# Fewer zero products on TensorE, the k rows filled in pieces, wv's low part on GpSimd, and a new order of calls

## The diff under test

Four things change. `keep_clock` takes a number of columns for one product; 1,792 columns of zero products stand ahead of the first transposes instead of five products of 512, one product of 512 follows them as before, and the two after the second transposes are gone. The memset of k_stack is cut into five pieces by heads (3, 4, 4, 3, 2), two of them ahead of the first power on GpSimd and three behind the second. The low part of wv moves from VectorE to GpSimd. And the calls stand in a new order on every engine, mostly with the same calls in it; the loads of the later batches of x and of wo are issued ahead of the first load of row maxima.

```diff
 # TensorE
-            def keep_clock(count):
+            def keep_clock(columns):
+                bank = claim(score_bank[0])
                 zero = mem[:].rearrange("p c h e -> p (c h e)")
-                for _ in range(count):
-                    pe.matmul(score_bank[0][:], zero[:, 0:P], zero, start=True, stop=True)
+                pe.matmul(bank[:].rearrange("p t n -> p (t n)")[:, 0:columns], zero[:, 0:P], zero[:, 0:columns], start=True, stop=True)
 
             pe.wait_ge(mem_zero, 1)
-            keep_clock(5)
+            for columns in (512, 512, 512, 256):
+                keep_clock(columns)
             transpose_rows(0)
-            keep_clock(1)
-            for part in range(4):
-                project_qk(0, part)
-            for tt in range(TT):
-                project_v(0, tt)
-            for k in range(2):
-                for u in range(2):
-                    hadamard(u, k, False)
+            keep_clock(512)
+            for k in range(0, 4):
+                project_qk(0, k)
+            project_v(0, 0)
+            hadamard(0, 0, False)
+            project_v(0, 1)
+            hadamard(1, 0, False)
+            hadamard(0, 1, False)
             transpose_rows(1)
-            keep_clock(2)
+            hadamard(1, 1, False)
             hadamard(0, 0, True)
             hadamard(1, 0, True)
             hadamard(2, 0, False)
             hadamard(2, 1, False)
             project_v(1, 0)
-            score(0)
             hadamard(0, 1, True)
-            score(1)
+            for k in range(0, 2):
+                score(k)
...
 # GpSimd
+            def fill_k(piece):
+                heads = slice(*((0, 3, 7, 11, 14, 16)[piece:piece + 2]))
+                pool.memset(k_stack[:, heads, :].bitcast(F32), 1.0).then_inc(stack_zero, 1)
+            def wv_low():
+                pool.wait_ge(wqkv_hi_s, 3)
+                pool.tensor_tensor(wqkv_lo[:, 2], wqkv_raw[:, 2], wqkv_hi[:, 2].bitcast(F32), ALU.subtract).then_inc(wv_lo_s, 1)
...
+            for k in range(0, 2):
+                fill_k(k)
             ln_power(0)
-            pool.wait_ge(ln_xn, TT)
-            pool.memset(k_stack[:].bitcast(F32), 1.0).then_inc(stack_zero, 1)
-            pool.memset(zeros[:], 0.0).then_inc(zeros_set, 1)
+            wv_low()
             ln_power(1)
+            for k in range(2, 5):
+                fill_k(k)
             for k in range(0, 2):
                 w2_raw_low(k)
...
 # VectorE
-            for m in range(3):
-                dve.wait_ge(wqkv_hi_s, m + 1)
-                dve.tensor_tensor(wqkv_lo[:, m], wqkv_raw[:, m], wqkv_hi[:, m].bitcast(F32), ALU.subtract).then_inc(wqkv_lo_s, 1)
-                if m == 0:
-                    low_hT(0)
+            wqkv_low(0)
+            low_hT(0)
+            wqkv_low(1)
             ln_statistics(1)
-            for k in range(0, 3):
-                rope_product(0, k)
+            rope_product(0, 0)
+            ln_normalise(1)
+            rope_product(0, 1)
             first_rope_sum(0)
-            ln_normalise(1)
+            rope_product(0, 2)
+            first_low_part(0)
             rope_product(0, 3)
-            first_low_part(0)
             first_rope_sum(1)
...
 # SyncE
-                    sp.wait_ge(stack_zero, 2)
+                    sp.wait_ge(stack_zero, 6)
...
+            late_loads()
             load_max(0)
-            late_loads()
             load_stacks(1, 0)
```

More of the change, by code:

```diff
@@ L322, in _ @@
             load_stacks(3, 0)
-            load_max(5)
+            for k in range(5, 7):
+                load_max(k)
             store(0)
-            load_max(6)
             load_stacks(3, 1)
@@ L543, in _ @@
+            exp_head(24)
             split_hid(2)
-            for k in range(28, 30):
+            exp_head(25)
+            evac_lin(2, 1)
+            for k in range(26, 29):
                 exp_head(k)
             split_max(4)
-            for k in range(30, 32):
-                exp_head(k)
[L549 to L556, removed]
@@ L557, in _ @@
-            split_parts(3, 0)
[L558 to L566, removed]
+            ffn_tanh(3)
+            exp_head(29)
+            ffn_tanh(4)
+            exp_head(30)
+            split_hid(3)
+            exp_head(31)
+            evac_att(1, 1)
+            exp_head(32)
+            evac_hT(3)
@@ L567, in _ @@
+            exp_head(33)
+            ffn_tanh(5)
+            exp_head(34)
+            ffn_tanh(6)
+            split_hid(4)
+            exp_head(35)
+            ffn_tanh(7)
+            for k in range(36, 38):
+                exp_head(k)
+            split_hid(5)
+            exp_head(38)
+            evac_h2T(1)
+            split_parts(3, 0)
             exp_head(39)
             ffn_tanh(8)
-            exp_elu(3)
+            split_hid(6)
             evac_att(2, 0)
+            split_hid(7)
@@ L587, in _ @@
[L587 to L598, removed]
+            exp_elu(3)
+            ffn_tanh(11)
+            exp_head(45)
+            split_hid(10)
+            split_parts(3, 1)
+            ffn_tanh(12)
@@ L599, in _ @@
+            exp_head(46)
+            split_hid(11)
+            split_max(6)
+            exp_head(47)
+            ffn_tanh(13)
+            evac_v(3)
+            evac_att(2, 1)
+            split_hid(12)
+            evac_kfT(3)
+            ffn_tanh(14)
+            for k in range(48, 52):
+                exp_head(k)
             ffn_tanh(15)
@@ L602, in _ @@
             evac_h2T(2)
[L603 to L606, removed]
+            for k in range(54, 56):
+                exp_head(k)
+            split_hid(13)
             evac_att(3, 0)
-            for k in range(16, 18):
-                ffn_tanh(k)
+            evac_lin(3, 0)
+            split_hid(14)
+            ffn_tanh(16)
+            split_hid(15)
             split_max(7)
-            evac_lin(3, 0)
+            ffn_tanh(17)
@@ L612, in _ @@
+            evac_lin(3, 1)
+            exp_head(56)
             ffn_tanh(18)
-            for k in range(16, 18):
-                split_hid(k)
-            for k in range(56, 58):
+            exp_head(57)
+            split_hid(16)
+            for k in range(58, 60):
                 exp_head(k)
-            evac_lin(3, 1)
-            exp_head(58)
+            split_hid(17)
+            exp_head(60)
+            split_hid(18)
+            for k in range(61, 63):
+                exp_head(k)
@@ L645, in _ @@
+            ffn_tanh(28)
+            split_hid(27)
             ffn_tanh(29)
             split_hid(28)
+            ffn_tanh(30)
+            split_hid(29)
+            ffn_tanh(31)
             for k in range(30, 32):
-                ffn_tanh(k)
-            for k in range(29, 32):
                 split_hid(k)
@@ L1111, in _ @@
             ln_normalise(7)
+            ffn_gate(23)
             low_h2T(3)
-            for k in range(23, 25):
-                ffn_gate(k)
+            ffn_gate(24)
             second_residual(2)
@@ L1375, in _ @@
+            project_qk(1, 0)
+            score(4)
+            project_qk(1, 1)
+            for k in range(5, 7):
+                score(k)
+            project_qk(1, 2)
+            score(7)
             transpose_features(0)
-            project_qk(1, 2)
+            project_qk(1, 3)
+            transpose_max(0)
             score(8)
-            transpose_max(0)
-            project_qk(1, 3)
+            memory(0)
             hadamard(2, 0, True)
+            score(9)
             hadamard(2, 1, True)
-            score(9)
+            read_memory(0, 0)
@@ L1408, in _ @@
             transpose_features(1)
-            project_qk(2, 1)
             for k in range(16, 18):
                 score(k)
+            for k in range(8, 10):
+                shifted(k)
+            score(18)
+            shifted(10)
+            score(19)
+            shifted(11)
+            score(20)
+            shifted(12)
+            score(21)
             memory(1)
-            shifted(8)
-            score(18)
-            shifted(9)
-            score(19)
+            shifted(13)
@@ L1433, in _ @@
             project_out(0, 0)
-            for k in range(0, 2):
-                project_v(2, k)
-            score(24)
+            read_memory(1, 0)
+            for k in range(24, 26):
+                score(k)
             for k in range(16, 18):
@@ L1508, in _ @@
[L1508 to L1522 removed]
+            for k in range(2, 4):
+                project_qk(3, k)
+            transpose_rows(5)
+            for k in range(40, 42):
+                score(k)
@@ L1523, in _ @@
+            for k in range(38, 40):
+                shifted(k)
+            for k in range(3, 5):
+                ffn_down(k)
+            for k in range(42, 44):
+                score(k)
+            products_v(2, 0)
+            for k in range(44, 46):
+                score(k)
             for k in range(0, 2):
@@ new lines, in _ @@
+            project_v(3, 0)
+            score(53)
+            for k in range(40, 42):
```

(55 more changed lines are left out.)

549 lines of the change are left out of this document (241 added, 308 removed).

## The computation

```python
# x: (4, 256, 256); 16 heads of 16; W1, W3: (1024, 256); W2: (256, 1024)
def attn(x):
    q, k, v = x @ Wq.T, x @ Wk.T, x @ Wv.T
    q, k = rope(q), rope(k)                       # before the split into heads
    q, k, v = heads(q), heads(k), heads(v)
    kf, qf = elu(k) + 1, elu(q) + 1
    mem = einsum('bhsd,bhse->bhde', kf, v)
    lin = einsum('bhsd,bhde->bhse', qf, mem) / einsum('bhsd,bhd->bhs', qf, kf.sum(2))[..., None]
    att = softmax(q @ k.T / 4) @ v
    g = sigmoid(gate)
    return merge(g * lin + (1 - g) * att) @ Wo.T
def ffn(x):
    return fwht(silu(x @ W1.T) * (x @ W3.T)) @ W2.T
x = x + attn(layernorm(x))
out = x + ffn(layernorm(x))
```

## Where the time went without the edit

| | before |
|---|---|
| time, median of 3 runs | 187.79 us (186.99 to 188.68) |
| profiled execution | 186.57 us, span 184.8 us |
| PE (TensorE products) busy | 175.6 us, 95% |
| PEld (weight loads) busy | 156.5 us, 85% |
| DVE (VectorE) busy | 148.5 us, 80% |
| ACT (ScalarE) busy | 97.2 us, 53% |
| POOL (GpSimd) busy | 87.0 us, 47% |
| granted TensorE clock | full over the whole span |
| chain that ended last | PE 80%, DVE 8%, DMA 3%, issue 3%, SP's queue 3% |

### Profiler output for the unedited kernel

The page is one execution under the profiler, slowest core; times in us unless marked ns, Lnnn a source line. Parts: engine busy times, 40 slices in busy tenths (PEclk is TensorE's granted clock), DMA queues, the critical chain, the costliest instruction groups (busy, mean ns, idle before and its releaser), DMA issues.

```text
span 184.8 us, 4051 instructions
## 1 busy us (share of the span) xinstructions
PE 175.6 (95%) x1464; PEld 156.5 (85%) x1464; DVE 148.5 (80%) x319; ACT 97.2 (53%) x195; POOL 87.0 (47%) x83
## 2 busy tenths in 40 slices
PE   6997899978999999999999999999999999999993
PEld 3486699956967997899899889979979998999992
DVE  7399799999999999888798879879767299845451
ACT  3261693774476858565376446754542783233260
POOL 8759079990785233940476316233130331413352
PEclk9999999999999999999999999999999999999999
DMA  5997450505006005100600421033000010000001
GB/s 166 324 403 259 116 141 3 173 19 158 5 6 175 0 4 144 37 4 6 171 0 4 124 58 57 2 91 90 0 4 0 4 62 0 0 4 28 30 4 57
DMA packets 12768, 13.54 MB, mean 73 GB/s; under 512 B 1516, under 2 KB 11980, under 8 KB 12748
## 3 DMA queue, kind: packets, MB, share of 16 engines
q1 hardware_dynamic: 11356, 12.10, 21.6%
q10 hardware_dynamic: 1392, 1.19, 2.2%
HBM read 5.71 MB, written 1.05 MB: 37 GB/s over the span
## 4 chain that ended last, share of the span: by engine, by line
PE 80%; DVE 8%; DMA 3%; issue 3%; SPq 3%; ACT 1%; POOL 1%; DVEq 0%; POOLq 0%; ACTq 0%
PE score_bank L1289 10%; PE down_bank L1311 8%; PE exp_bank L1208 8%; PE score_bank L1189 7%; PE pv_bank L1223 7%; PE exp_bank L1289 5%; PE score_bank L1293 5%; PE score_bank L1342 5%; PE pv_bank L1267 4%; PE down_bank L1315 4%; PE misc_bank L1255 3%; DVE xn L815 3%; PE misc_bank L1160 3%; PE exp_bank L1293 2%; SPq L296 2%
## 5 line engine op out<-in xcount | busy, mean ns | idle before, releaser
L690 POOL TENSOR_TENSOR hid_lo<-wide_raw,hid_hi 128x256 fp32r<-128x256 f32 x32 | 23.7, 747 | 59.8 <-ACT hid_hi L435 59.8
L831 DVE TENSOR_REDUCE rowmax_pad<-score_bank 128x2 f32<-128x512 f32 x64 | 42.4, 684 | 6.6 <-PE score_bank L1189 6.0
L405 ACT ACTIVATE prob<-exp_bank 128x512 f32<-128x512 f32 x48 | 27.2, 598 | 8.9 <-PE exp_bank L1208 7.4
L1189 PE MATMUL score_bank<-k_stack,q_stack 128*128 128x256 f32 x128 | 25.6, 293 | 0.4 <-DMA k_stack<-part_lo 0.4
L1208 PE MATMUL exp_bank<-q_stack,k_stack 128*128 128x256 f32 x128 | 25.3, 296 | 0.2 <-ACT prob L405 0.2
L1289 PE MATMUL score_bank<-h2T_hi,w_hi 128*128 128x256 f32 x80 | 21.1, 287 | 0.0
L1189 PEld LDWEIGHTS score_bank<-k_stack,q_stack 128*128 128x128 f32 x128 | 19.2, 189 | 1.8 <-DMA k_stack<-part_lo 0.6
L435 ACT ACTIVATE hid_hi<-wide_raw 128x256 fp32r<-128x256 f32 x32 | 13.0, 415 | 14.4 <-DVE wide_raw L945 7.0
L1289 PE MATMUL score_bank<-h2T_hi,w_lo 128*128 128x256 f32 x80 | 20.5, 279 | 0.0
L1208 PEld LDWEIGHTS exp_bank<-q_stack,k_stack 128*128 128x128 f32 x128 | 19.0, 189 | 1.7 <-issue 0.8
L1311 PE MATMUL down_bank<-w_hi,hid_hi 128*128 128x256 f32 x64 | 17.0, 288 | 0.0
(11 more groups left out here) (147 smaller groups left out, 449.4 us busy)
## 6 DMA issues: line engine op xcount, KB each, us to landing
q_stack<-part_hi SPq DMA_DIRECT2D x16, 128.0 KB
k_stack<-part_hi SPq DMA_DIRECT2D x14, 128.0 KB
xs<-in_x SPq DMA_DIRECT2D x4, 256.0 KB, 3.2
prob<-in_w2T SPq DMA_DIRECT2D x1, 1024.0 KB, 9.2
wide_raw<-in_w1T SPq DMA_DIRECT2D x1, 1024.0 KB, 11.2
wide_raw<-in_w3T SPq DMA_DIRECT2D x1, 1024.0 KB, 12.5
q_stack<-part_lo SPq DMA_DIRECT2D x8, 128.0 KB
out_y<-xs SPq DMA_DIRECT2D x8, 128.0 KB, 1.8
```

The lines of the kernel that those rows point to most:

```text
L405: act.activation(prob_of(n), exp_bank[n % 2][:], ACT.Exp, scale=SCALE).then_inc(prob_s, 1)
L690: pool.tensor_tensor(hid_lo[:, n % 3, :], ffn_work[n % 3], hid_hi[:, n % 3, :].bitcast(F32), ALU.subtract).then_inc(hid_lo_s, 1)
L831: dve.tensor_reduce(rowmax[g % 2][:, h, :], score_bank[n % 2][:], AX.X, ALU.max).then_inc(rowmax_s, 1)
L1189: mm = pe.matmul(bank[:, tt, :], q_stack[:, h, tt * P:tt * P + P], k_stack[:, h, :], start=True, stop=True)
```

## Expected

TensorE was taken to bound the kernel, provided VectorE, full until about 80 us, follows. Gains of 3.9 us at the start, less 1.2 us taken back and zero for the reordering, gave minus 2.7 us: 185.1 us, range 182.4 to 188.2.

## On the chip

Run time went up by 2.4%.

The change made the kernel slower: 191.84 us (median of 4 runs, 190.87 to 192.62) against 188.24 us (4 runs, 186.99 to 189.64), a ratio of 1.0239 with a 95% interval of 1.0183 to 1.0295. The profiled execution took 190.87 us, its span is 189.0 us.

A forecast was written before the change was run, and what follows sets the result against it.

The forecast's parts named there:

- TensorE sets the end: Whole kernel: TensorE idles only 9.2 us of the 184.8 us span, so removing its idle time or filler pays if VectorE follows.
- The first transposes 0.7 us earlier: Start: three filler passes fewer free TensorE at about 6.7 us, xn is ready at 7.3 us; gain 0.7 us.
- 3.2 us more from the second transposes: Ahead of the low parts' Hadamard products: four filler passes go, 1.9 us; batch 1's transposes stop waiting for xn, 1.3 us.
- beside memsets: Batch 1's xn comes three VectorE operations earlier, beside memsets instead of a GpSimd tensor operation that made it take 2.66 us.
- the 3.9 us forecast: Gains at the start, before the take-back: 0.7, 1.9 and 1.3 us; VectorE also loses wv's low part, about 0.7 us.
- The reordered middle and end at zero: Later calls: reordering leaves TensorE's work the same and it is nearly gapless there, so zero gain or loss.
- What the forecast took back: 1.2 us off the gain: w2 low parts start about 1 us later; VectorE, nearly full at 40 to 60 us, limits it.
- The way to the other side: VectorE eats the lead at 40 to 80 us, new TensorE waits of some 5 us: about 189.5 us; over 1% slower 0.12.

## Afterwards

### Why the prediction was wrong

The forecast was 185.1 us, 2.7 us less; the kernel took 191.84 us, 3.6 us more than before.

**TensorE sets the end: right.** The span of the profiled execution grew from 184.8 to 189.0 us, and TensorE's idle time by the same 4.2 us, from 9.2 to 13.4 us.

**The first transposes 0.7 us earlier, by fewer zero products in front of them: too large.** They came at 7.62 instead of 7.90 us. Their input, the normalised rows xn, was ready at 7.47 us; 7.3 us was forecast. The fills of k_stack that now stand ahead of the power on GpSimd also held up VectorE's addition of epsilon on two elements, which took 0.96 us beside them and 0.17 us before. And the zero passes ran at the slow clock for longer in that execution, 8 passes in 6.34 us against 10 in 6.62 us.

**3.2 us more from the second transposes, 1.9 us of zero products behind them that become "useful work" and a wait of 1.3 us for xn that goes: the first step that failed.** The filler stood in time that TensorE could not use. The second transposes did come 2.2 us earlier, but then TensorE waited 0.96 us for the low part of w2 on GpSimd and 1.65 us for ScalarE's copy of v, and the first scores started at 23.20 instead of 23.10 us. VectorE had gained little: its low part of the transposes, which the products in front of the scores need, ended at 21.84 us, against 22.21 us before. The forecast had xn fast "beside memsets"; it took 2.30 us beside three fills of k_stack, almost the 2.66 us of before. With the new start and the old order behind it the kernel took 0.9986 of the time before (0.9941 to 1.0032), so of the 3.9 us forecast the interval leaves at most 0.6% (1.1 us). In its trace VectorE's first row maximum began 0.5 us earlier than before, and by 43 us the lead was 0.1 us, behind a wait of TensorE for VectorE that is as long as before (1.5 us). With the copy of v moved earlier too, the wait for it came back as one of 3.2 us for VectorE, and the kernel took 1.0055 of the time before.

**"The reordered middle and end at zero": the step that cost the sign.** The main cause of the outcome is the new order of the calls behind 23 us: with the old order put back there, and the new start kept, the ratio to the time before went from 1.0239 to 0.9986. Behind 24 us TensorE's waits went from 2.4 to 5.4 us: those for loads of stacks from 0.4 to 2.8 us, and one of 2.0 us for VectorE's row maximum. The forecast put this at zero because the products were the same and lay nearly gapless, but that they lay gapless was a property of the old order and said nothing of another one. Within the new order:

- About half is shown by a run. The three small gate operations on VectorE, on four elements each, went from a place where GpSimd is idle to one where it runs tensor operations. There they lose the pair of SBUF ports that the two engines share and took 3.2 us instead of 0.5 us (the two long ones end as an instruction of GpSimd ends), on an engine that has no time to spare there. TensorE stood idle 1.98 us, and its granted clock over 40 to 48 us was 0.79, worth at most 1.7 us (about 1.3 us by the two traces laid side by side). With this one call moved back the ratio fell to 1.0114 (1.0067 to 1.0160). The same move forward made in the kernel before cost only 0.44%, as other operations there lost the ports less in exchange.
- The other half stays open. With the old order between 23 and 67 us and the new one only behind 67 us the kernel took 1.46% more than before (0.95 to 1.97%), so the late order costs too. How much of it the changed kernel pays is not shown: in the kernel with the seam TensorE waits 2.7 us behind 67 us, in the changed kernel 1.4 us, in the kernel before 0.4 us. Waits for stacks as such did not prove to be the cause: with three calls moved in front of the longest they went altogether, 1.1 us of waits for VectorE's row maxima came in their place, and the time stayed (1.0143 against 1.0146, each to half a percent). VectorE running late is what is left as the reason, argued from those waits and not isolated by a run.

**What the forecast took back, 1.2 us for VectorE and GpSimd: too small.** The low parts of w2 did start 1.2 us later (14.31 instead of 13.09 us; about 1 us was forecast). What was missing is that VectorE's operations get longer while GpSimd has the shared ports: its busy time grew from 148.5 to 153.3 us although it lost an operation of 0.7 us.

**The way to the other side: right in kind, not in its terms.** It named a new order that opens waits for stacks or banks of some 5 us on TensorE, and 189.5 us. Waits behind 24 us grew by 3.0 us, 2.4 us of them for stacks. VectorE's small operations at the shared ports were not in it, and neither was the clock: the four runs of the changed kernel had a mean granted clock of 0.982 to 0.990, nineteen runs of the kernel before 0.989 to 1.0. The clock alone explains little of the loss. Of those nineteen, twelve at 0.989 to 0.991 had spans of 185.4 to 187.3 us and seven at 0.997 or more 184.3 to 186.7 us, all shorter than the 189.0 to 190.7 us of the changed kernel.

### What to carry to other kernels

Zero products that keep TensorE busy are only worth removing if the work behind them is ready: look at which engine's result ends the next wait, not at the filler's length. And look at what the filler divides: with it, a late VectorE left TensorE idle for 1.94 us at a stretch and the clock stayed full; without it, for 3.3 us, and the clock fell to half. Where an order is tuned, "the same calls in another order" is a term of its own in the sum, and the small ones count: for each VectorE operation that moves, look at what GpSimd runs at the new place, since an operation of 0.15 us can take 1.9 us there. To find which part of a large reordering costs, put back the old order behind one seam, check the seam for waits that neither parent has, and lay the trace beside a parent's to see where the time is lost: in the kernel with the seam at 67 us the same VectorE operations were at most 0.4 us late between 42 us and the seam, and the span was 2.6 us longer.

### What the runs showed of the hardware

**A race for the shared ports decides a stretch.** In nine profiled executions with the new start, the xn of the second layer norm, two operations of VectorE, has two lengths: 2.29 to 2.30 us in five and 3.44 to 3.46 us in four. With the old order behind the start:

```profile
12.08 2.30 DVE L867 TENSOR_SCALAR xn<-xs,mv,rstd 128x256 f32<-128x256 f32 x2
```

and in the kernel with the new order from 67 us on and three ready calls ahead of the late stack:

```profile
12.18 3.45 DVE L865 TENSOR_SCALAR xn<-xs,mv,rstd 128x256 f32<-128x256 f32 x2
```

In the first, one of the two operations ends at 13.76 us, just behind GpSimd's second fill (13.61 us), and the other at 14.37 us, soon after GpSimd's first subtraction for w2 begins (14.19 us). In the second, one ends at 14.33 us, behind the third fill (14.18 us), and the other at 15.63 us, behind that subtraction (15.48 us). TensorE then waits 3.3 us in one piece instead of 1.7 us for the copy of v, and its clock over 18 to 28 us was 0.66:

```profile
18.00:28.00 10.00, 6.65 (x37) 6.61 (x36) 7.83 (x10) 6.32 (x7) 4.66 (x4) 0.66 0.65 153
```

Another kernel with the longer xn, with the old order up to 87 us, was 2.3 us behind the one with the shorter xn at 24 us and still 2.3 us behind at 91 us. What the longer xn costs, with the idle stretch and the half clock behind it, is not had back there.

**Which operations wait.** Beside GpSimd's tensor operations a tensor_scalar on four elements took 1.90 us and a reciprocal on four elements 0.18 us, as alone. The row maxima took 684 ns on average in both kernels. A sum of two tensors of 128x512 in SBUF took 1.05 to 1.07 us instead of 0.68 us. A memset on GpSimd held a tensor_scalar up as well (0.96 us instead of 0.17 us).

**The length of an idle stretch alone does not tell whether the clock falls.** The granted clock fell behind idle stretches of 3.15 us (to 0.50 over 24 to 30 us), of 1.98 us (to 0.79 over 40 to 48 us), of 1.47 us with one of 0.5 us close behind it (to 0.79 over 40 to 48 us, in the kernel before with the gate operations moved forward), and of 0.94 and 1.64 us close together (to 0.79 over 20 to 28 us). In other executions it stayed full behind stretches of 1.45 us, of 1.94 us, and of 0.92 and 1.68 us close together. The time at which it rose at the start differed as well. The same eight zero passes took 6.34 us in the changed kernel and 5.16 us in the one with the new order from 67 us on:

```profile
1.44 5.16 PE L1420 MATMUL score_bank<-mem 128*128 128x512 f32 x8 [1.44 <-DVE mem L830]
```

That the time at which the clock rises differs from run to run is also what the Trainium skill says, page TensorE: Matmul & The Clock Gate, section What's actually happening.

**A stretch at half clock cost little where TensorE then waits for VectorE anyway.** In the kernel with the new order from 67 us on the clock was 0.79 over 20 to 28 us, and VectorE's row maxima of the first batch came 1.4 us later than in the kernel with the old order there at full clock. At 42 us they were 0.24 us apart: TensorE's next wait there, for VectorE's xn, was 0.9 us instead of 1.5 us and took up much of it.
